# Second feed-forward product with rows on the partitions, its bias put into the bank beforehand

### Which function is being tuned?

```python
x = x + gnn0(layernorm(x), x2, adj)
z = layernorm(x)
w = z @ wr + br                         # one weight for each row
sel = top_k(w, 2048)[:2047]
h = gelu(z @ w1 + b1)                   # 128 -> 512
y = (h @ w2 + b2) * w[:, None]          # 512 -> 128
x = x + z; x[sel] += y[sel]             # rows outside sel get no y
x = x + sens(adj) @ (layernorm(x) @ W + B)
x = x + moe(layernorm(x))               # 8 experts, top 2
```

### Which lines change?

The second product takes the hidden rows as the stationary operand and the weights as the moving one, so that its result has rows on the partitions: four products of 128 columns in place of one of 512 for each of the four blocks of the hidden layer. ScalarE writes the bias, the same for all partitions, into the bank before the first of them (`place_bias`), and they add to it; two banks take turns. The copy to `yT` and the turning back are gone, and ScalarE scales straight from the product's bank. The scaling of the last chunk is asked one chunk earlier on ScalarE, the counts stand one place later among the products on TensorE, and two of GpSimd's steps change places.

```diff
-    COUNT_FROM, COUNT_STEP = 16, 4
+    COUNT_FROM, COUNT_STEP = 17, 4
...
-        COUNT, TURN, YTURN = 1, 5, 4
+        COUNT, TURN = 1, 5
 
         def down_bank(f):
-            return bank[5 if f == NC - 1 else 0]
+            return bank[4 if f % 2 else 0]
...
             for f in range(NC):
+                if f >= 2:
+                    with_ffn(f - 2)
                 if f + 2 < NC:
                     zp_low(f + 2)
-                if f >= 2:
-                    with_ffn(f - 2)
...
-            def ffn_evac(f):
+            def place_bias(f):
+
+                if f == 0:
+                    act.wait_ge(rw_in, 16)
+                    act.wait_ge(ax_evac, 2)
+                elif f == 1:
+                    act.wait_ge(merge_read, NC)
+                else:
+                    act.wait_ge(y_ready, CT * (f - 1))
+                act.activation(down_bank(f)[:, :].rearrange("p (t d) -> p t d", t=CT), R("b2").unsqueeze(1).to_broadcast([P, CT, D]),
+                               ACT.Copy).then_inc(bias_placed, 1)
+
+            def ffn_scale(f):
+
                 act.wait_ge(down_done, HB * (f + 1))
-                if f:
-
-                    act.wait_ge(yt_done, f)
-                act.activation(yT, down_bank(f)[:, :], ACT.Identity, bias=W("ffn_b2")).then_inc(yT_ready, 1)
-
-            def ffn_scale(f):
-
-                act.wait_ge(yt_done, f + 1)
                 act.wait_ge(w_ready, f + 1)
                 for k in range(CT):
                     t = f * CT + k
-                    act.activation(VM[:, t, :], bank[YTURN][:, k * D:(k + 1) * D], ACT.Copy, scale=wtok[:, t:t + 1]).then_inc(y_ready, 1)
+                    act.activation(VM[:, t, :], down_bank(f)[:, k * D:(k + 1) * D], ACT.Copy, scale=wtok[:, t:t + 1]).then_inc(y_ready, 1)
...
-                if f:
-                    ffn_evac(f - 1)
+                if f == 0:
+                    place_bias(0)
+                    place_bias(1)
+                else:
                     ffn_scale(f - 1)
+                    if f + 1 < NC:
+                        place_bias(f + 1)
 
 
             for i in range(NC):
                 if i == 1:
-                    ffn_evac(NC - 1)
-                if i == 2:
                     ffn_scale(NC - 1)
...
             def ffn_down(f, k):
                 pe.wait_ge(h_ready, HB * f + k + 1)
-                if k == 0 and 0 < f < NC - 1:
-
-                    pe.wait_ge(yT_ready, f)
-                if k == 0 and f == NC - 1:
-
-                    pe.wait_ge(zphi_ready, f + 1)
+                if k == 0:
+                    pe.wait_ge(bias_placed, f + 1)
                 a = cols["ffn_w2"][0] + k * D
-                pe.matmul(down_bank(f)[:, :], wp1[:, a:a + D], hidden(f)[:, k, :], start=k == 0, stop=k == HB - 1).then_inc(down_done, 1)
-
-            def ffn_turn(f):
-                pe.wait_ge(yT_ready, f + 1)
-
-                pe.wait_ge(merge_read, NC)
-                if f:
-                    pe.wait_ge(y_ready, CT * f)
                 for t in range(CT):
-                    last = pe.transpose(bank[YTURN][:, t * P:(t + 1) * P], yT[:, t * P:(t + 1) * P], ident[:, :])
-                last.then_inc(yt_done, 1)
+                    last = pe.matmul(down_bank(f)[:, t * D:(t + 1) * D], hidden(f)[:, k, t * P:(t + 1) * P], wp1[:, a:a + D],
+                                     start=False, stop=k == HB - 1, skip_group_check=True)
+                last.then_inc(down_done, 1)
...
                     place = between(place)
-                    if k == 1 and f >= 2:
-                        ffn_turn(f - 2)
...
                 place = between(place)
-                if k == 1:
-                    ffn_turn(NC - 2)
...
             neighbours(0, (0, 1))
-            ffn_turn(NC - 1)
```

More of the change, by code:

```diff
@@ L253, in build_program @@
         res = hT[:, 2, :].rearrange("p (t d) -> p t d", t=CT)
-        yT = z[:, :, :].rearrange("p t d -> p (t d)")
         def xa(f):
@@ L325, in build_program @@
         up_done, h_ready, down_done = sem("up_done"), sem("h_ready"), sem("down_done")
-        yT_ready, yt_done, y_ready, xa_ready, xa_used = sem("yT_ready"), sem("yt_done"), sem("y_ready"), sem("xa_ready"), sem("xa_used")
+        bias_placed, y_ready, xa_ready, xa_used = sem("bias_placed"), sem("y_ready"), sem("xa_ready"), sem("xa_used")
         upw_ready, zphi_ready, zplo_ready = sem("upw_ready"), sem("zphi_ready"), sem("zplo_ready")
@@ L1756 @@
             ("moe_b1", g["L1_ffn_b1"].reshape(8 * 4, P).T),
-            ("moe_b2", g["L1_ffn_b2"].T),
-            ("ffn_b2", g["L0_ffn_b2"][:, None])):
+            ("moe_b2", g["L1_ffn_b2"].T)):
         if name == "gnnW":
@@ L1765 @@
     rows, parts, at = {}, [], 0
-    for name, names in (("bm", ["L0_gnn_bm"]), ("bg", ["L1_ffn_bg"]),
+    for name, names in (("bm", ["L0_gnn_bm"]), ("bg", ["L1_ffn_bg"]), ("b2", ["L0_ffn_b2"]),
                         ("br", ["L0_ffn_br"]), ("wr", ["L0_ffn_wr"]), ("eps", ["L0_gnn_eps1", "L0_gnn_eps2"])):
```

### What does the profiler show before the change?

How to read it: one execution, slowest core, us unless ns; L and a number is a source line. 1 busy time by engine, 2 the same in 40 slices (tenths; PEclk the granted TensorE clock), 3 DMA queues, 4 the chain that set the end, 5 groups by cost and what they waited for, 6 DMA issues and landing times.

```text
span 552.4 us, 7161 instructions; the slowest of 8 cores (551.9 to 553.0 us)
## 1 busy us (share of the span) xinstructions
PE 544.6 (99%) x2470; PEld 434.9 (79%) x2470; DVE 409.1 (74%) x784; ACT 351.6 (64%) x531; POOL 165.8 (30%) x154
## 2 busy tenths in 40 slices
PE   8999999999999999999999999999999999999997
PEld 4788888888888888888888878888765665889876
DVE  5666686777687879869687786766649878636897
ACT  5777876866686766657765773464236666738763
POOL 2322376300331006011123121411203341416684
PEclk9999999999999999999999999999999999999999
DMA  8999979799599977986999989995069801950000
GB/s 236 312 302 330 310 236 300 224 293 305 164 311 270 262 227 238 287 255 192 279 286 301 299 247 259 236 266 185 1 211 284 266 1 21 265 172 1 3 0 19
DMA packets 38468, 119.53 MB, mean 216 GB/s; under 512 B 4128, under 2 KB 5408, under 8 KB 38432
## 3 DMA queue, kind: packets, MB, share of 16 engines
q1 hardware_dynamic: 38432, 119.08, 72.0%
HBM read 102.03 MB, written 17.04 MB: 216 GB/s over the span
## 4 chain that ended last, share of the span: by engine, by line
PE 84%; DVE 8%; ACT 2%; issue 2%; DMA 2%; POOL 1%; SPq 1%; DVEq 0%; ACTq 0%; POOLq 0%
PE bank L1391 24%; PE bank L1393 24%; PE bank L1392 24%; PE bank L1475 4%; PE bank L1442 3%; PE bank L1576 3%; DMA raw<-stream_dram 2%; DVE hfull L1310 1%; PE bank L1432 1%; DVE XU L1242 1%; DVE hlo L1318 1%; ACT ahi L649 1%; PE bank L1484 1%; DVE alo L930 1%; POOL hlo L611 0%
## 5 line engine op out<-in xcount | busy, mean ns | idle before, releaser
L930 DVE TENSOR_TENSOR alo<-raw,ahi 128x1024 fp32r<-128x1024 f32 x126 | 166.0, 1322 | 89.4 <-ACT ahi L649 88.8
L649 ACT ACTIVATE ahi<-raw 128x1024 fp32r<-128x1024 f32 x126 | 133.0, 1057 | 115.8 <-PE bank L1393 113.8
L1391 PE MATMUL bank<-ahi,xhi 128*128 128x512 f32 x512 | 201.8, 394 | 1.9 <-DVE alo L930 1.0
L1392 PE MATMUL bank<-alo,xhi 128*128 128x512 f32 x512 | 199.6, 390 | 0.0
L1393 PE MATMUL bank<-ahi,xlo 128*128 128x512 f32 x512 | 199.3, 389 | 0.0
L1391 PEld LDWEIGHTS bank<-ahi,xhi 128*128 128x128 f32 x512 | 96.1, 188 | 24.1 <-issue 1.7
L1392 PEld LDWEIGHTS bank<-alo,xhi 128*128 128x128 f32 x512 | 96.2, 188 | 20.3 <-issue 0.7
L1393 PEld LDWEIGHTS bank<-ahi,xlo 128*128 128x128 f32 x512 | 96.1, 188 | 20.3
L548 POOL TENSOR_TENSOR phi<-stage,cp 128x512 fp32r<-128x512 f32 x16 | 21.1, 1319 | 95.5 <-DMA stage<-moe_w_dram 95.5
L524 POOL TENSOR_SCALAR rs_v<-mv 128x4 f32<-128x4 f32 x7 | 4.2, 606 | 138.4 <-DVE mv L989 138.4
L611 POOL TENSOR_TENSOR hlo<-hfull,hhi 128x512 fp32r<-128x512 f32 (+1 forms) x24 | 31.1, 1326 | 9.7 <-ACT hhi L840 9.7
(11 more groups left out here) (246 smaller groups left out, 806.2 us busy)
## 6 DMA issues: line engine op xcount, KB each, us to landing
raw<-stream_dram SPq DMA_DIRECT2D x126, 512.0 KB, 7.0
sens<-stream_dram SPq DMA_DIRECT2D x16, 512.0 KB, 6.5
sens_dram<-sens SPq DMA_DIRECT2D x16, 512.0 KB, 8.6
wt<-sens_dram SPq DMA_DIRECT2D x8, 1024.0 KB, 9.9
stage<-moe_w_dram SPq DMA_DIRECT2D x16, 256.0 KB, 7.5
parts_dram<-phi SPq DMA_DIRECT2D x16, 256.0 KB, 7.3
parts_dram<-plo SPq DMA_DIRECT2D x16, 256.0 KB, 10.0
w1hi<-parts_dram SPq DMA_DIRECT2D x4, 512.0 KB, 21.5
```

The costliest lines, as they stand in the source:

```text
L649: act.activation(ahi[n % R1][:, :], raw[n % A1][:, :], ACT.Copy).then_inc(hi_ready, 1)
L930: dve.tensor_tensor(alo[n % R1][:, :], raw[n % A1][:, :], ahi[n % R1][:, :].bitcast(f32), ALU.subtract).then_inc(lo_ready, 1)
L1391: pe.matmul(dst, whi, mhi, start=start, stop=False)
L1392: pe.matmul(dst, whi, mlo, start=False, stop=False)
```

### What were the times without the change?

| | us |
|---|---|
| time, median of 3 runs | 555.81 (555.6 to 556.45) |
| profiled execution, its own time | 555.6 |
| its span, the eight cores | 551.9 to 553.0 |
| TensorE busy on the page's core | 544.6 (99%) |
| VectorE busy | 409.1 (74%) |
| ScalarE busy | 351.6 (64%) |
| GpSimd busy | 165.8 (30%) |
| DMA in the stretch 450 to 470 us | 1% |

### What was predicted before the run?

TensorE bounds the feed-forward stage, but the end hangs on VectorE's top-k search, which gains about 0.85 us through TensorE's counts: 555.8 - 0.85, about 555.0 us, range 553.6 to 556.3.

### Faster or slower?

Run time stayed within half a per cent, up by 0.42%.

| | before | changed |
|---|---|---|
| time, median, us | 555.83 | 558.3 (557.86 and 558.76) |
| ratio to before, 95% interval | | 1.0042 [1.0024, 1.0060] |
| profiled execution, its own time, us | 555.6 | 557.86 |
| spans of the eight cores, us | 551.9 to 553.0 | 553.2 to 556.1 |
| cores whose mean clock is 0.997 or less | 0 of 8 | 3 of 8 (5 in the other run) |

The change made the kernel 0.42% slower. Of its four executions two had one die at a lower clock and are left out, so the change's own runs are two; all medians and ratios here are of runs without that.

A forecast was written before the change was run, and what follows sets the result against it.

The forecast's parts named there:

- the second product with rows on the partitions costs 0.89 us instead of 0.86: Feed-forward stage, TensorE: each of 32 second products grows by about 0.03 us, 1.0 us in all, costing what the merge does.
- the path to a slower kernel: 128-column products expose weight loads, 3.8 us instead of 1.0 over 32, and counts come later; end near 557.3 us; slower 0.10.
- TensorE ends the stage 2.5 us earlier: Feed-forward stage: seven turnings give back 3.1 us, the first count's wait some 0.4, products cost 1.0 more.
- the wait of some 2 us: Ahead of the last chunk's sums: TensorE arrives 2.9 us earlier and waits some 2 us for VectorE's chain.
- little of TensorE's saved time reaches the end: VectorE's top-k search needs TensorE's counts only until 450.80 us, then is busy until its selections at 462.95 us.
- VectorE's chain gets 0.8 to 0.9 us shorter: VectorE's top-k search gains about 0.8 to 0.9 us through TensorE's counts; the kernel's end moves by this smaller gain.
- 1.8 + 0.4 - 0.5 - 0.7: At VectorE's last count wait: four turnings 1.8 us, first count 0.4, less dearer products 0.5 and the later count place 0.7.
- slack: ScalarE in the feed-forward stage loses eight copies, gains eight bias writes, and has time to spare; no gain given.

### Why was the prediction wrong?

The change took 558.3 us against 555.8, 0.42% more [0.24, 0.60]; 555.0 us had been forecast, with 0.8 to 0.9 us gained through VectorE's search. The main cause has two parts. VectorE's chain from the last merge's copy to the selections, which sets when the last chunk's sums can start (23.0 us behind the selections before and after), grew by 0.9 us (49.5 to 50.4), because GpSimd's operations came earlier and held up its short ones. And TensorE, which came to these sums 1.3 us earlier after that copy, waited 2.35 us there (0.17 us before), behind which the granted clock fell to 0.50 of full speed, the lower of its two levels (1.2 GHz), on three of eight cores, so that the sums took up to 5.38 us instead of 3.69.

1. That the second product with rows on the partitions costs 0.89 us instead of 0.86 was right: the trace shows 1.78 us for two. So the path to a slower kernel that the prediction named, weight loads that show at 0.12 us a product, did not occur; the 0.12 us was an assumption that no row shows.
2. That TensorE ends the stage 2.5 us earlier was half right. Counted from the last merge's copy its neighbour sums start 53.3 us later, before 54.4: 1.2 us gained. The rest went into waits for VectorE, 1.0 us at the second count and about 0.5 at the tenth. So it reached the last chunk's sums 1.3 us earlier, not 2.9, and the wait of some 2 us that was foreseen came about by another sum, 1.3 us and the 0.9 us by which VectorE's chain grew.
3. That little of TensorE's saved time reaches the end, and that only through VectorE's counts, was right. Given back 3.5 us of turnings without use, TensorE still waited 1.60 us at the end, VectorE waited 4.3 us for counts instead of 2.9, and its chain took 51.5 us instead of 50.4. With GpSimd early in both, the turnings' removal is thus worth 1.1 us of the chain. The kernel with them took 1.0044 times the time before, against 1.0042 with the change.
4. That VectorE's chain gets 0.8 to 0.9 us shorter is the step that failed: it got 0.9 us longer. The gain was reckoned only from when counts arrive (its terms, 1.8 + 0.4 - 0.5 - 0.7, even give 1.0 us), with the operations between them taken as fixed. There was less waiting for counts (2.9 us instead of 4.4), but the same operations took 47.5 us instead of 45.1. Operations that need 0.16 and 0.23 us took 0.80 and 1.24 us and ended with the GpSimd operation that ran beside them. GpSimd came earlier because ScalarE no longer copied with the bias and then waited for the turning back: it had the input for GpSimd's low part ready 12.2 us after the last merge's copy instead of 13.3. The prediction had put this relief down as slack. TensorE's faster pace is not what did it: with the turnings back on TensorE and nobody waiting for them, the operations still took 47.2 us. That ScalarE's relief is the reason is read from the trace and from what the runs rule out; no run gave ScalarE its copies back. With the same operations on all engines, GpSimd's held back until VectorE asked a count and one pair of them swapped, VectorE's took 44.2 us, and the chain up to the selections was 49.1 us instead of 50.4 (49.5 before the change).
5. The prediction foresaw a wait of some 2 us at the end and gave it no price; the range ended at 556.3. With ten products without use in that wait no clock fell in nine runs, the chain up to the selections stayed at 50.4 us, and the kernel took 556.04 us, 1.0006 [0.9996, 1.0015] of the time before, against 1.0042 with the change. So the unpriced wait is worth up to 0.36%, about 2.0 us. This is no share of the loss that could be set beside step 4: holding GpSimd back, with the clock still falling on two to six cores, brought the time to the same 1.0006 [0.9997, 1.0015], and both in one kernel gave no more, 1.0006 [0.9990, 1.0022]. That each of the two causes costs time is shown; how the 0.42% divides between them is not.

Two other readings of step 4 fell. The change had also swapped two of GpSimd's steps and asked the counts one place later; putting back either made the chain longer, to 52.0 and 51.5 us, and left the kernel at 1.0061 [1.0046, 1.0075] and 1.0048 [1.0034, 1.0063]. So both moves shortened the chain; in time neither kernel is clearly apart from the changed one. These runs, and that with turnings without use, also show that the size of the collision term was never predicted well: moves of single steps or counts, or waits, brought the operations' total to anything between 44.2 and 50.0 us.

That held-up operations end with GpSimd's is what the Trainium skill states, in SBUF — State Buffer, Who interferes with whom: GpSimd and a VectorE instruction with two SBUF inputs, or in a two-port mode, take a shared port pair as an exclusive lock for a whole instruction, and who issues first has it. This trace agrees in both directions, 0.80 us for VectorE where GpSimd was first, and 1.60 us instead of 1.28 for GpSimd where VectorE was (before the change, at 426.86 us).

The clock is set by how busy TensorE has lately been, says the Trainium skill in TensorE: Matmul & The Clock Gate, What's actually happening; the granted 0.50 behind the 2.35 us wait on three cores agrees, and so does the 1.00 on all cores once the wait was filled.

On single cores the sum closes. Core 6, the slowest of the profiled execution, has 3.7 us more of span than before (556.1 and 552.4): it reached the last merge's copy 1.2 us later, where the cores spread from 412.6 to 414.0 us, its chain was 0.95 us longer, and from the selections to the end it took 1.5 us more. Why it reached the copy later is not shown. The three cores whose clock fell took 91.5 to 91.7 us from the selections to the end, the five others 90.0 to 90.1 us, as all eight did before.

One part stays open. The measured time exceeds the slowest core's span by 1.7 to 1.8 us in every run of the change and of what was made from it, and by 2.8 us in the median of the kernel before (2.0 to 3.3) on the chip that ran the kernel with the filled wait, 2.3 us (1.7 to 3.1) on another. So about 1 us of the longer span does not show in the time. No run looked for the reason. It is why the kernel with the filled wait comes out level although its slowest span is 1.1 us longer (554.3 and 553.2 us in the median). Open as well is why the two repairs do not add up, with the chain at 49.1 us, 0.4 us under the kernel before, and the wait filled. And the changed kernel has two runs only and was not run again beside its variants, so its 1.0042 and their ratios are compared through the kernel before.

### What carries over to other kernels?

When work is taken from an engine that is not the last to arrive, ask what starts sooner for it and whom that meets: here an early GpSimd step of 1.3 us held up a chain of VectorE operations of 0.2 us. Price the wait that the saved time turns into as well, since a wait of 2 us can be followed by sums at half the clock, and the slowest of eight cores pays. If such a wait stays, work without use in it can pay: here it took off 0.36%.

### What was not expected of the hardware?

- Ten bf16 products of 512 columns without use, 2.1 us of TensorE's work, made the changed kernel about 2.0 us faster (from 1.0042 to 1.0006 of the time before).
- All eight cores waited 2.35 us, and three or five had their clock fall. With waits of 2.0 us it was two to six cores in eleven runs, with 1.60 us none in seven of eight runs, with 0.17 us none in twenty (each wait read in one profiled execution).
- A VectorE operation on one element a partition can last 1.16 us beside GpSimd (0.16 alone), in the run with the counts put back (core 3, at 437.86 us).
